# Two transformer layers on one core: the feed-forward loop unrolled, broadcasts regrouped, a copy moved

### What is the reference?

```python
xn = layernorm(x)
x = x + attn0(xn) + ffn0(xn)     # attn0: 32 heads of 16, one K and V for all heads, biases
                                 # ffn0: (silu(xn @ Wg) * (xn @ Wu)) @ Wd, 512 -> 1376 -> 512
xn = layernorm(x)
x = x + attn1(xn) + ffn1(xn)     # attn1: rotary, causal, 32 heads on 8 K/V heads
                                 # ffn1: 512 -> 512 plus 2 of 8 LoRA experts per token
```

### Which lines change?

The feed-forward's loops are written out. Only chunk 0 is loaded, normalised and transposed ahead of it; chunks 1 to 3 are normalised and transposed within round 0, each one chunk ahead of its use. A slot of the next round is split in the last chunk of a round, as soon as that slot's last product is done. The input chunks and the first weight loads alternate in the DMA queue. The bias additions on GpSimd move from the normalisation to groups 1 to 8 of each attention. Batch 0's inverses are spread in four pairs with three maxima between them (instead of eight single ones in a row), and batch 1's four at a time. `COPY_AT` goes from 5 to 3.

```diff
-COPY_AT = 5
+COPY_AT = 3
+NORMS = [(None, c, None, k) for c in range(QC) for k in (0, 2)]
...
-        norms = [(None, c, None, k) for c in range(QC) for k in range(KC)] if n == GROUPS - 2 else []
-        blocks.append(r[0][:2] + before + norms + r[0][2:] + r[1][:2] + [(n, 0, None, None)] + r[1][2:])
+        first = r[0]
+        if n == GROUPS - 2:
+            first = first[:2]
+            for i, norm in enumerate(NORMS):
+                first = first + r[0][2 + 3 * i:5 + 3 * i] + [norm]
+            first = first + r[0][2 + 3 * len(NORMS):]
+        blocks.append(first[:2] + before + first[2:] + r[1][:2] + [(n, 0, None, None)] + r[1][2:])
...
-            load_ffn0(range(0, 2))
+            for g in range(NCH):
+                load_x(g)
+                if g < W_SLOTS:
+                    load_ffn0([g])
+            load_ffn0(range(W_SLOTS, W_SLOTS + 2))
             load_projections(0)
-            load_ffn0(range(2, FT))
+            load_ffn0(range(W_SLOTS + 2, FT))
...
-                pool.wait_ge(bias_in[l], 16)
-                for t in range(TT):
-                    pool.wait_ge(S["xn_ready"], t + 1)
-                    pool.tensor_tensor(acc[:, t, :], acc[:, t, :], bias_o[:, :], ALU.add).then_inc(S["acc_biased"], 1)
...
+                        if c == 1 and 1 <= n <= TT // 2:
+                            if n == 1:
+                                pool.wait_ge(bias_in[l], 16)
+                                pool.wait_ge(S["b_evac"] if l else S["y_evac"], TT if l else TT * len(ROUNDS) + 1)
+                            for t in (2 * n - 2, 2 * n - 1):
+                                pool.tensor_tensor(acc[:, t, :], acc[:, t, :], bias_o[:, :], ALU.add).then_inc(S["acc_biased"], 1)
...
+                    def w_high(j):
+
+                        r, n = divmod(j, W_SLOTS)
+                        act.wait_ge(S["raw_in"][j % 2], 48 * (j // 2 + 1))
+                        if r and n < W_SLOTS - 1:
+                            act.wait_ge(S["slot_free"], (W_SLOTS - 1) * NCH * (r - 1) + (W_SLOTS - 1) * (NCH - 1) + n + 1)
+                        elif r:
+                            act.wait_ge(S["y_ready"], TT * r)
+                        for raw, hi in zip(weight_views(w_raw[:, j % 2, :], j), weight_views(w_hi[:, n, :], j)):
+                            act.activation(hi, raw, ACT.Copy).then_inc(S["whi_done"], 1)
...
                     for r, js in enumerate(ROUNDS):
+                        for c in range(NCH):
+                            after = c == NCH - 1 and r < len(ROUNDS) - 1
+                            gate(r, c, 0)
+                            if r == 0 and c < NCH - 1:
+                                copy_T(c + 1)
+                            x_high(c + 1)
+                            gate(r, c, 1)
+                            if r == 0 and c < 2:
+                                deviation(0, c + 2)
+                            if after:
+                                w_high(ROUNDS[r + 1][0])
+                            if len(js) > 2:
+                                gate(r, c, 2)
+                            if after:
+                                for j in ROUNDS[r + 1][1:]:
+                                    w_high(j)
...
+                    first_moments(0)
+                    normalise(0, 0)
+                    w_low(0)
+                    first_moments(1)
+                    dve.wait_ge(S["xnT_ready"], TPC)
+                    x_low(0)
+                    w_low(1)
+                    normalise(0, 1)
+                    w_low(2)
...
-                        o = xnT[:, h, c * CH:(c + 1) * CH]
-                        dve.tensor_tensor(o, o, src[:, 0:CH], ALU.mult).then_inc(S["x_done"], 1)
+                        o = xnT[:, h:h + 2, c * CH:(c + 1) * CH]
+                        dve.tensor_tensor(o, o, src.rearrange("p (k q) -> p k q", k=2), ALU.mult).then_inc(S["x_done"], 1)
...
                 if l == 0:
-                    for t in range(TT):
+                    for t in range(TPC):
                         transpose_x(t)
-                    pe.wait_ge(S["xnT_ready"], TT)
...
                             last.then_inc(S["gu_ready"], 1)
+                            if n == 0 and r == 0 and c < NCH - 1:
+                                pe.wait_ge(S["y_evac"], c * TPC + 1)
+                                for t in range((c + 1) * TPC, (c + 2) * TPC):
+                                    transpose_x(t)
...
-                        with pe.Fori(0, NCH // 2) as i:
-                            for half in range(2):
-                                chunk_of_round(r, js, 2 * i + half, half)
+                        for c in range(NCH):
+                            chunk_of_round(r, js, c)
...
-                    pe.wait_ge(S["y_evac"], TT * len(ROUNDS) + 1)
+                    pe.wait_ge(S["hid_done"], NCH * FT + 1)
...
-                def broadcast(dst, c, k):
+                def broadcast(dsts, c, k0):
-                    rows = slice(32 * k, 32 * (k + 1))
                     for a in range(TPC):
-                        mm = pe.matmul(dst[:, a * P:(a + 1) * P], sel[rows, a, :], inv[rows, c, :], start=True, stop=True,
-                                       tile_position=(32 * k, 0))
+                        for k, dst in enumerate(dsts, k0):
+                            rows = slice(32 * k, 32 * (k + 1))
+                            mm = pe.matmul(dst[:, a * P:(a + 1) * P], sel[rows, a, :], inv[rows, c, :], start=True, stop=True,
+                                           tile_position=(32 * k, 0))
                     return mm
...
-                    cost = [500 if item[1] is None else 0 if item[3] is None else w + 100 for *item, k0, k1, w in todo]
+                    cost = [900 if item[1] is None else 0 if item[3] is None else w + 100 for *item, k0, k1, w in todo]
```

More of the change, by code:

```diff
@@ L47 @@
 HALF = P // 2
-XN_RING = [8, TT]
+XN_RING = [4, TT]
 NX = TPC * HG
@@ L100, in norms_through @@
     items = [item for block in max_blocks() for item in block]
-    return items.index((None, QC - 1, None, KC - 1)) + 1
+    return items.index(NORMS[-1]) + 1
 def tail_ring():
@@ L161, in build @@
             x_lo = fb("x_lo", [P, 2, KC, CH], F32R)
-            xn0 = fb("xn0", [P, XN_RING[0], D])
+            xn0 = fb("xn0", [P, 8, D])
             sil = xn0[:, 0:2, :]
@@ L199, in build @@
         used[0] = XN1
-        xn = [[xn0[:, i, :] for i in range(XN_RING[0])], [region(D) for _ in range(XN_RING[1])]]
+        xn = [[xn0[:, 4 + i, :] for i in range(XN_RING[0])], [region(D) for _ in range(XN_RING[1])]]
         res = xn[1][0:8]
@@ L269, in sems @@
             names += ((
-                     "gu_ready silu_done prod_done hhi_done hid_done whi_done w_ready xhi_done xc_ready y_ready "
+                     "gu_ready silu_done prod_done hhi_done hid_done whi_done w_ready xhi_done xc_ready slot_free y_ready "
                      "y_evac ").split(), (
@@ L305, in _, with load_x @@
         def _(sp):
-            for g in range(NCH):
+            def load_x(g):
                 sp.dma_start(acc[:, g * TPC:(g + 1) * TPC, :],
@@ L448, in attention @@
                     if l == 0 and n == 2:
-                        sp.wait_ge(S["acc_biased"], TT)
-                        sp.dma_start(bias_o[:, :], bbase.partition_broadcast(P)).then_inc(bias_in[1], 16)
                         sp.wait_ge(S["q_ready"], NCH * NQ)
@@ L455, in attention @@
                         load_output_weight(1)
-            load_ffn0(range(0, 2))
+                        sp.wait_ge(S["acc_biased"], TT)
+                        sp.dma_start(bias_o[:, :], bbase.partition_broadcast(P)).then_inc(bias_in[1], 16)
+            for g in range(NCH):
[3 more added lines that the diff above has]
+            load_ffn0(range(W_SLOTS, W_SLOTS + 2))
             load_projections(0)
-            load_ffn0(range(2, FT))
+            load_ffn0(range(W_SLOTS + 2, FT))
             for l in (0, 1):
@@ L565, in copy_T @@
                         act.wait_ge(S["xn_T"], t + 1)
-                        src = bank(T_BANKS[t % 4] if l else t % 2)
+                        src = bank(T_BANKS[t % 4] if l else 4 + t % 4)
                         act.activation(xnT[:, :, t * P:(t + 1) * P], src.rearrange("p (k q) -> p k q", k=KC), ACT.Copy).then_inc(S["xnT_ready"], 1)
@@ L585, in _ @@
                         copy_hl(g)
[L586 to L589, removed]
                 if l == 0:
-                    def x_high(p, tokens):
-                        act.activation(x_hi[:, p, :, :], xnT[:, :, tokens], ACT.Copy).then_inc(S["xhi_done"], 1)
-                    x_high(0, slice(0, CH))
-                    for r, js in enumerate(ROUNDS):
[L597 to L603, removed]
-                            for half in range(2):
[L605 to L611, removed]
@@ new lines, in x_high @@
+                    def x_high(c):
+                        act.wait_ge(S["xnT_ready"], min(TT, (c + 1) * TPC))
```

(116 more changed lines are left out.)

### What did one profiled run look like?

One profiled execution on the slowest core, in us unless ns is written; L12 is line 12 of the kernel. 1 busy time (PEld: TensorE's weight loads), 2 busy tenths in 40 slices (PEclk: granted clock), 3 DMA queues, 4 the chain that ended last, 5 costly groups with the idle time before them and its releaser, 6 DMA issues.

```text
span 2173.4 us, 29733 instructions
## 1 busy us (share of the span) xinstructions
PE 1995.2 (92%) x10864; PEld 1007.7 (46%) x10864; DVE 1430.5 (66%) x1888; ACT 1092.7 (50%) x2174; POOL 238.9 (11%) x606
## 2 busy tenths in 40 slices
PE   3999999998999999999999988998798989989989
PEld 2878787733333333333344347544433333333436
DVE  7444444516888888888874837349677777777643
ACT  3221211132777777778763852114266666666562
POOL 5000000000000000000000103000023223232230
PEclk6999999996999999999995999999699999999899
DMA  4010100042122111211120001004221121212102
GB/s 170 25 29 15 35 6 0 0 124 80 28 46 69 29 31 39 42 29 31 29 69 4 8 5 52 1 5 118 66 39 41 32 47 28 46 33 40 26 11 81
DMA packets 79206, 87.43 MB, mean 40 GB/s; under 512 B 19072, under 2 KB 52864, under 8 KB 79072
## 3 DMA queue, kind: packets, MB, share of 16 engines
q1 hardware_dynamic: 79072, 85.67, 15.7%
HBM read 55.20 MB, written 20.71 MB: 35 GB/s over the span
## 4 chain that ended last, share of the span: by engine, by line
PE 74%; DVE 10%; ACT 8%; SPq 3%; issue 2%; DMA 1%; POOL 0%; DVEq 0%; ACTq 0%; POOLq 0%
PE ps L1306 18%; PE ps L1336 11%; PE ps L1029 7%; PE ps L1030 7%; PE ps L1031 7%; ACT arena L702 6%; PE ps L1332 5%; PE ps L1253 5%; PE ps L1163 4%; PE ps L1259 4%; DVE arena L938 3%; PE ps L1119 3%; PE ps L1192 2%; SPq L421 2%; ACT arena L693 1%
## 5 line engine op out<-in xcount | busy, mean ns | idle before, releaser
L938 DVE TENSOR_REDUCE arena<-ps 128x1 f32<-128x1024 f32 (+7 forms) x1024 | 975.5, 988 | 254.7 <-PE ps L1256 145.5
L702 ACT ACTIVATE arena<-ps 128x512 f32<-128x512 f32 (+3 forms) x1792 | 876.0, 555 | 476.7 <-PE ps L1336 235.8
L1306 PE MATMUL ps<-arena 128*17 128x512 f32 (+3 forms) x3584 | 444.8, 569 | 22.9 <-ACT arena L693 22.9
L1259 PE MATMUL ps<-slots 48*128 48x512 f32 x1024 | 414.6, 483 | 9.4 <-DVE arena L938 8.5
L1336 PE MATMUL ps<-slots 50*128 50x512 f32 x1024 | 391.9, 463 | 21.1 <-ACT arena L702 11.2
L1336 PEld LDWEIGHTS ps<-slots 50*128 50x128 f32 x1024 | 175.0, 190 | 328.6 <-ACT arena L702 268.5
L1253 PE MATMUL ps<-slots 96*128 96x512 bf16 (+3 forms) x768 | 220.6, 345 | 25.4 <-DVE arena L938 13.0
L1332 PE MATMUL ps<-slots 98*128 98x512 bf16 (+3 forms) x768 | 216.9, 336 | 19.7 <-DMA slots<-arena 16.8
L1259 PEld LDWEIGHTS ps<-slots 48*128 48x128 f32 x1024 | 176.1, 196 | 60.8 <-DVE arena L938 34.5
L547 POOL TENSOR_SCALAR_AFFINE_SELECT arena<-arena 128x128 f32<-128x128 f32 x512 | 145.7, 292 | 430.6 <-ACT arena L702 419.5
L609 ACT ACTIVATE xn<-ps 128x512 f32<-128x512 f32 (+1 forms) x44 | 26.3, 598 | 276.3 <-PE ps L1031 276.3
(11 more groups left out here) (126 smaller groups left out, 1869.6 us busy)
## 6 DMA issues: line engine op xcount, KB each, us to landing
slots<-qparts SPq DMA_DIRECT2D x96, 128.0 KB, 3.5
qparts<-arena SPq DMA_DIRECT2D x32, 256.0 KB
xnT<-arena SPq DMA_DIRECT2D x256, 32.0 KB
slots<-qparts SPq DMA_DIRECT2D x96, 64.0 KB, 3.3
qparts<-arena SPq DMA_DIRECT2D x48, 128.0 KB
slots<-qparts SPq DMA_DIRECT2D x32, 192.0 KB, 3.7
w_raw<-in_wgu SPq DMA_DIRECT2D x20, 256.0 KB, 3.6
acc<-in_x SPq DMA_DIRECT2D x4, 1024.0 KB, 8.9
```

The costliest lines, as they stand in the source:

```text
L702: act.activation(prob[local % P_RING][:, q0:CH], bank(local % SP_RING)[:, q0:CH], ACT.Exp, scale=SCALE).then_inc(S["p_ready"], 1)
L938: dve.tensor_reduce(maxes[c][:, h * TPC + qt:h * TPC + qt + 1], src[:, 0:max_width(l == 1, c, qt)], AX_X, ALU.max).then_inc(S["x_done"], 1)
L1259: last = pe.matmul(dst[:, k0:k1], q_slot[u][r:r + ROWS[0], c, h % 2, qt * P:(qt + 1) * P].bitcast(F32R), k_slot[u][r:r + ROWS[0], k0:k1].b ...
L1306: mm = pe.matmul(bank(7)[32 * h:32 * h + DH + 1, q0:CH], v_slot[n % SLOTS][:, kt, :], prob[idx % P_RING][:, q0:CH], start=(kt == 0), stop= ...
```

### How fast was the old version?

| | before |
|---|---|
| median of three runs | 2179.88 us |
| the profiled execution, its own time | 2175.31 us |
| its span in the profile | 2173.4 us |
| TensorE busy | 1995.2 us (92%) |
| VectorE busy | 1430.5 us (66%) |
| ScalarE busy | 1092.7 us (50%) |
| GpSimd busy | 238.9 us (11%) |
| mean granted TensorE clock | 0.944 |

### What happened to the run time?

Run time went down by 5.9%.

The changed kernel takes 2045.61 us (median of four, 2042.39 to 2052.83), the kernel before beside it 2174.23 us; the ratio is 0.9407, 95% interval 0.938 to 0.9435. It is 128.6 us faster. The prediction said 2133, 47 us faster.

A forecast was written before the change was run, and what follows sets the result against it. TensorE, busy 92% of the span, was taken to set the time almost everywhere. Start 11, boundaries 13, end 1, inverses 18 and output copy 6, less 2 for bias additions, made 47 us faster: 2133 us, range 2110 to 2160.

The forecast's parts named there:

- The output copy: Attention: TensorE waits 22.9 us for the copy; two exponentials sooner takes perhaps 6, as ScalarE then delays two scores instead.
- the start: Feed-forward start: first matmul near 25 instead of 49.9 us gains 25; later chunks' transposes and VectorE stalls leave net 11.
- the boundaries: Feed-forward round boundaries: waits for converted weights vanish, and so do the few microseconds at half clock behind each; 13 together.
- the end: Feed-forward end: the later wait for its last sums gives 1 us.
- The inverses: Batch 0's inverses in attention: spread pairs between score matmuls mostly keep TensorE's clock; 18 of up to 31 us lost.
- The danger that was named: Inverses: each spread pair drops the clock for itself, costing up to 90 us, ending near 2240; any slower result 0.04.
- The bias additions: Moved to GpSimd time in the attention; in layer 1 they precede masks and cost perhaps 2 us.

### Why was the prediction wrong?

The direction was right, and every part gained, the one that was forecast as a loss too. The forecast of 47 us met 128.6. The faster kernel is no single cause's: the feed-forward gave 44 us, the earlier output copy about 40, batch 0's inverses about 31 and the moved bias additions 9, each by the stretch of the trace where it acts.

The output copy, forecast at 6, was the largest miss. The step was "perhaps 6, as ScalarE then delays two scores instead": it priced TensorE's 22.9 us of waits for the copy and then took most of it back. With the copy alone moved, in the kernel before, the time fell by 37 us; with it alone put back, in the changed kernel, 52 us returned, 40 of them in the half groups of the attentions. ScalarE delays little, because it is idle between scores (in 300 us of the kernel before it waited 64.9 us for TensorE): TensorE's waits for exponentials in layer 0's 25 half groups rose from 5.9 to 8.4 us, while its 14.8 us of waits for the copy there went to nothing, and a half group of layer 0 became 0.54 us shorter. The second share was in no term: the copy releases the store of the output, and the transfer of the next row maxima stands behind that store in the same in-order queue. TensorE's wait for that transfer in layer 1 was 16.8 us, is 1.8, and was 18.5 with nothing but the copy put back. Part of those waits were up to 2.9 us long, and behind the longest the granted clock was 0.50 for 6.8 us, which came off too.

The feed-forward, forecast at 11 for the start, 13 for the boundaries and 1 for the end, gave 44. The first matmul came at 20.3 us, not near 25: the copies took 2.6 us and not about 4, the low part of x 2.30 and not the 3.27 it took before, and the weight's conversion was hidden wholly. The 48 transposes were priced by the 16 first ones, 3.62 us, which ran at half pace; between matmuls 16 take 1.75, so 5 and not 11. VectorE, with statistics and normalising in round 0, did not hold TensorE up at all: its window of 103.1 us is 103.07 busy. The boundaries, forecast at 13, were mis-sized, mechanism right: with the weights split behind the last chunk again the kernel took 16.5 us more, three waits of 3.57 us and about 6 us lost to matmuls at the half clock behind them. The three rounds took 315.1 us before and 300.4 now, 5 of these transposes, so the boundaries gave about 20, and little is left for the loops written out.

The inverses, forecast at 18, gave 31 in the profile, but not by the step that the prediction put, that "spread pairs between score matmuls should mostly keep the clock". The changed kernel fell to the half clock for 4 us, and the same code in three other kernels for 0, 21 and 38 us, against 68 before. Nor does the fall need the row of eight: in the kernel before the second broadcast was already slow, and in the changed kernel the fall came ahead of the first pair. With eight single broadcasts in a row the changed kernel took 2078.6 us against 2045.6, with four pairs in a row 2060.5. By an estimate from the lengths of these stretches and their clocks, the new form saves about 7 us as such, and some 23 of the 31 are that the half clock was shorter in the one profile than in the other. Over whole executions the new form does help, since the time with singles is clear of the changed kernel's; but how much of the 23 is the form's and how much luck stays open, and that spreading the pairs adds to it is not shown. The danger that was named, each pair dropping the clock for itself, did not occur.

The bias additions, forecast to cost 2, gave 9 between the attentions; with layer 1's put back beside the normalisation that stage of the profile took 277.9 us again and not 268.8. The median time rose by 2 only, within the noise, so the 9 are shown for the stage and not for the whole. The prediction looked only at where they went, not at what they left: beside them VectorE's normalising operations took 1022 ns each, without them 541. The Trainium skill, page "SBUF — State Buffer", section "SBUF: two separate sides", says that VectorE and GpSimd share one pair of ports, which a VectorE instruction takes in a two-port mode or with two inputs in SBUF, and that whichever instruction holds it blocks the other until it ends; this case's trace agrees in that VectorE slows down, 1022 against 541 ns, and no run here shows that the ports are the reason. The start probably gained by it too: in the kernel before, layer 0's additions ran on GpSimd from 25.7 to 49.1 us, and beside them four normalising operations of VectorE took 5.69 us, where the four of the chunk ahead had taken 1.91, and the low part of x 3.27, now 2.30. No run tells this share of the start's gain from that of the chunks moved behind it. In the attention, where the additions now stand, VectorE reads the scores for its maxima from PSUM, and the half groups take the same time with and without them.

### What carries over to other kernels?

A wait for an engine is not a price by itself: follow what that engine's instruction also releases, here a store with another transfer behind it in the same queue, and look whether the engine that is to work sooner was idle; both together made 6 forecast microseconds 40. When work is moved, price its absence at the old place as well as its presence at the new one. And take an instruction's duration from a stretch like the one it will stand in: transposes took half as long between matmuls as at the start, where the matmuls too ran at half their later pace.

### What did the runs show of the hardware?

TensorE stayed at the half clock (0.50 granted, 1.2 of 2.4 GHz) for 60 us and more in the kernel before, from about 1131 to 1198 us, although it was busy for 62.0 of the 64 us from 1136 on; it had idled 1.4 us in the 5 us ahead of the fall. The same instructions of that group fell for 0, 4 and 38 us in the profiles of three kernels that share them, so the length does not follow from them alone. In the feed-forward with the weights split behind the last chunk, the same wait of 3.57 us was followed by some 3.5, 6 and 3 us of slow matmuls, 0.43 us apart in place of 0.23, at three boundaries.
